# Edge passes in groups of four chunks: one one-hot instruction, one wait and four products in a row per group

**Profiler page.** How to read it: one execution, slowest core, us unless ns; L and a number is a source line. 1 busy time by engine, 2 the same in 40 slices (tenths; PEclk the granted TensorE clock), 3 DMA queues, 4 the chain that set the end, 5 groups by cost and what they waited for, 6 DMA issues and landing times. The chain is left out here.

```text
span 8950.1 us, 76412 instructions
## 1 busy us (share of the span) xinstructions
PE 6512.8 (73%) x23406; PEld 3748.9 (42%) x23406; DVE 4643.4 (52%) x10961; ACT 1002.3 (11%) x2285; POOL 3817.6 (43%) x3732
## 2 busy tenths in 40 slices
PE   2695687864857867748677968766787888886686
PEld 2474353324633333336443433245333322433575
DVE  8417436775235545552336477777354387355211
ACT  0111201111210010012122011112000000000121
POOL 0388304761517737715200037600475376574232
PEclk9998756666976566659885566677766999665898
DMA  0111122333613323326201114400233476332454
GB/s 24 35 39 11 39 103 74 106 90 94 177 50 105 105 61 105 105 58 171 80 15 59 76 51 108 96 17 6 80 105 84 123 210 185 93 105 63 160 161 131
DMA packets 335711, 796.84 MB, mean 89 GB/s; under 512 B 77773, under 2 KB 189364, under 8 KB 321146
## 3 DMA queue, kind: packets, MB, share of 16 engines
q0 software_dynamic: 202752, 490.97, 21.6%
q1 hardware_dynamic: 132563, 300.99, 9.8%
HBM read 714.20 MB, written 77.06 MB: 88 GB/s over the span
## 5 line engine op out<-in xcount | busy, mean ns | idle before, releaser
L1827 PE MATMUL bank<-arena 128*125 128x256 f32 (+3 forms) x5824 | 3011.4, 623 | 807.5 <-DMA arena<-TAB,arena 378.8
L1812 POOL DMA_INDIRECT arena<-TAB,arena x2080 | 1967.6, 946 | 1599.1 <-DMA TAB<-arena 962.3
L1827 PEld LDWEIGHTS bank<-arena 128*125 128x125 f32 x5824 | 1240.9, 263 | 2576.6 <-DVE arena L1845 841.7
L1865 DVE TENSOR_TENSOR arena<-bank,arena 125x256 f32 (+3 forms) x2912 | 1359.2, 467 | 1381.2 <-PE bank L1827 1233.7
L1812 POOL DMA_INDIRECT arena<-TABa,arena x832 | 806.1, 969 | 1629.2 <-SPq L138 1374.1
L1469 POOL DMA_INDIRECT REC<-arena x400 | 510.4, 1276 | 447.8 <-DVE arena L1667 326.2
L1845 DVE TENSOR_SCALAR arena<-arena 128x125 f32<-128x125 f32 x2080 | 669.2, 322 | 51.5 <-DMA TAB<-arena 51.4
L1111 PE MATMUL bank<-arena 128*128 128x256 f32 x2048 | 489.1, 396 | 137.5 <-DVE arena L1269 70.4
L1060 POOL DMA_INDIRECT SUM<-arena x192 | 307.0, 1599 | 629.1 <-DVE arena L1281 594.2
L1278 DVE TENSOR_TENSOR arena<-bank,arena 128x512 f32<-128x512 f32 x96 | 66.5, 692 | 928.5 <-PE bank L1125 928.5
L301 PE MATMUL bank<-arena 128*125 128x256 f32 (+2 forms) x1600 | 430.7, 427 | 160.4 <-issue 40.1
(11 more groups left out here) (466 smaller groups left out, 6498.5 us busy)
## 6 DMA issues: line engine op xcount, KB each, us to landing
arena<-L_ffn_pack SPq DMA_DIRECT2D x32, 2054.0 KB, 8.6
arena<-L_ffn_pack SPq DMA_DIRECT2D x64, 1026.0 KB, 5.6
arena<-TAB,arena POOLq DMA_INDIRECT x2080, 2.8
arena<-SLR SPq DMA_DIRECT2D x52, 500.0 KB
arena<-DLR SPq DMA_DIRECT2D x52, 500.0 KB
arena<-TABa,arena POOLq DMA_INDIRECT x832, 2.8
TAB<-arena SPq DMA_DIRECT2D x20, 625.0 KB
arena<-L_ffn_b SPq DMA_DIRECT2D x96, 128.0 KB, 5.5
```

Source lines behind the costliest of these rows:

```text
L1812: e.indirect_dma_start(out=m.G[k % RING][:, 0:m.width], out_offset=None, in_=m.table[:, :], in_offset=bass.IndirectOffsetOnAxis(ap=eidx[:, ...
L1827: e.matmul(ps[0:P, 0:m.full], m.S[k % SRING], m.G[k % RING], start=True, stop=True).then_inc(*put("pass_p", m.g, "summed", k))
L1865: e.tensor_tensor(o, banks.of(m.g, "added", k)[0:P, 0:m.full], o, ALU.add).then_inc(*put("pass_v", m.g, "added", k))
```

**Starting point.**

- time, median of 3 runs: 8953.26 us (8950.82 to 8959.1)
- profiled execution, its own time: 8951.91 us
- its span: 8950.1 us
- mean granted TensorE clock: 0.747
- TensorE matmul busy: 6512.8 us (73%)
- VectorE busy: 4643.4 us (52%)
- GpSimd busy: 3817.6 us (43%)
- ScalarE busy: 1002.3 us (11%)

**Task.**

```python
def _scatter_add(tgt, idx, src, axis=0):
    return tgt.at[idx].add(src)

def _segment_sum(src, seg, n):
    return jax.ops.segment_sum(src, seg, n)

x = -0.0003713 + 1 * jax.random.normal(jax.random.fold_in(_gk, 1), (3125, 256), jnp.float32)
src = jax.random.randint(jax.random.fold_in(_gk, 2), (50000,), 0, 3125, jnp.int32)
dst = jnp.minimum((3125 * jax.random.uniform(jax.random.fold_in(_gk, 3), (50000,)) ** 2.0).astype(jnp.int32), 49999)
_o = jnp.argsort(dst, stable=True)
src = src[_o]
dst = dst[_o]
```

**Change tried.** Gathers, one-hots, products and adds are now ordered by groups of four chunks, with 3 buffers of a group each (12 chunks) for rows and for one-hots. One VectorE instruction compares 4 x 125 columns with the four chunks' destinations; where edges have weights, a second one multiplies. TensorE waits once per group, for the last of its four rows, and then does four products into four banks. ScalarE copies a group's factors in one instruction. The gather remains one indirect DMA a chunk, and each add waits for the add before it rather than for VectorE's last instruction. The buffers of layers 1 and 3 move to the region of XN.

```diff
-    RING, SRING = 6, 4
-    PASSES = []
+    GR, RING = 4, 3
+    GROUPS = KC // GR
...
-            self.G = [at(ring + i * self.full, self.full, p=128) for i in range(RING)]
-            self.S = [at(ring + RING * self.full + i * P, P, p=128) for i in range(SRING)]
+            n = GR * self.full
+            self.G = [at(ring + i * n, GR, self.full, p=128) for i in range(RING)]
+            self.S = [at(ring + RING * n + i * GR * P, GR, P, p=128) for i in range(RING)]
...
     def pass_pool(e, m, ready=None):
         if ready:
             e.wait_ge(*of(*ready))
-        for k in range(KC):
-            if k >= RING:
-                e.wait_ge(*of(m.g, "summed", k - RING))
-            e.indirect_dma_start(out=m.G[k % RING][:, 0:m.width], out_offset=None, in_=m.table[:, :],
-                                 in_offset=bass.IndirectOffsetOnAxis(ap=eidx[:, k:k + 1], axis=0)).then_inc(
-                *land("pass_g%d" % (k % RING), m.g, "rows", k))
+        for n in range(GROUPS):
+            if n >= RING:
+                e.wait_ge(*of(m.g, "summed", n - RING))
+            for k in range(GR):
+                e.indirect_dma_start(out=m.G[n % RING][:, k, 0:m.width], out_offset=None, in_=m.table[:, :],
+                                     in_offset=bass.IndirectOffsetOnAxis(ap=eidx[:, n * GR + k:n * GR + k + 1], axis=0)
+                                     ).then_inc(*land("pass_g%d" % (n % RING), m.g, "rows", n))
 
     def pass_pe(e, m):
-        for k in range(KC):
-            ps, before = banks.take(m.g, "added", k)
-            if before:
-                e.wait_ge(*of(*before))
-            e.wait_ge(*of(m.g, "onehot", k))
+        for n in range(GROUPS):
+            if n == 0:
+                for i in range(8):
+                    if banks.held[i]:
+                        e.wait_ge(*of(*banks.held[i]))
+            if n > 1:
+                e.wait_ge(*of(m.g, "added", n - 2))
+            e.wait_ge(*of(m.g, "onehot", n))
             if m.heads:
-                e.wait_ge(*of(m.g, "extra", k))
-                e.wait_ge(*of(m.g, "weighed", k))
+                e.wait_ge(*of(m.g, "extra", n))
+                e.wait_ge(*of(m.g, "weighed", n))
             else:
-                e.wait_ge(*of(m.g, "rows", k))
-            e.matmul(ps[0:P, 0:m.full], m.S[k % SRING], m.G[k % RING], start=True, stop=True).then_inc(
-                *put("pass_p", m.g, "summed", k))
+                e.wait_ge(*of(m.g, "rows", n))
+            for k in range(GR):
+                ins = e.matmul(banks.aps[n % 2 * GR + k][0:P, 0:m.full], m.S[n % RING][:, k, :], m.G[n % RING][:, k, :],
+                               start=True, stop=True)
+                ins.then_inc(*put("pass_p", m.g, "summed", n, k))
...
     def pass_dve(e, m):
         offs = []
...
+        def onehot(n):
+            if n < GROUPS:
+                s, ks = m.S[n % RING], slice(n * GR, (n + 1) * GR)
+                if n >= RING:
+                    e.wait_ge(*of(m.g, "summed", n - RING))
+                ins = e.tensor_tensor(s, bcast(iotaL, GR), bcast(edl[:, ks], P, 2), ALU.is_equal)
+                if m.weight is not None:
+                    settle(e, ins, "pass_v")
+                    ins = e.tensor_tensor(s, s, bcast(m.weight[:, ks], P, 2), ALU.mult)
+                ins.then_inc(*put("pass_v", m.g, "onehot", n))
+
+        def weigh(n):
+            if m.heads and n < GROUPS:
+                c = m.width // m.heads
+                e.wait_ge(*of(m.g, "rows", n))
+                for k in range(GR):
+                    v = m.G[n % RING][:, k, 0:m.width].rearrange("p (h c) -> p h c", c=c)
+                    ins = e.tensor_tensor(v, v, bcast(m.factor[:, n * GR + k, :], c, 2), ALU.mult)
+                ins.then_inc(*put("pass_v", m.g, "weighed", n))
+
+        def add(n):
+            for j in range(GR):
+                k = n * GR + j
...
+                o = arena[0:P, bass.ds(offs[k % 16] + m.acc0, m.full)]
+                e.wait_ge(*of(m.g, "summed", n, j))
+                if k:
+                    e.wait_ge(*of(m.g, "sum", k - 1))
+                e.tensor_tensor(o, banks.aps[n % 2 * GR + j][0:P, 0:m.full], o, ALU.add).then_inc(
+                    *put("pass_v", m.g, "sum", k))
...
         e.wait_ge(*last("pass_v"))
         onehot(0)
         onehot(1)
-        for k in range(KC + 1):
-            onehot(k + 2)
-            if m.heads and k < KC:
-                weigh(k)
-            if k:
-                add(k - 1)
+        weigh(0)
+        for n in range(GROUPS):
+            onehot(n + 2)
+            weigh(n + 1)
+            add(n)
         e.wait_ge(*last("pass_v"))
```

More of the change, by code:

```diff
@@ L1795, in __init__ @@
             self.full = width + self.heads
-            self.G = [at(ring + i * self.full, self.full, p=128) for i in range(RING)]
-            self.S = [at(ring + RING * self.full + i * P, P, p=128) for i in range(SRING)]
+            n = GR * self.full
+            self.G = [at(ring + i * n, GR, self.full, p=128) for i in range(RING)]
+            self.S = [at(ring + RING * n + i * GR * P, GR, P, p=128) for i in range(RING)]
             self.acc = at(acc, T, self.full)
-            self.end = ring + RING * self.full + SRING * P
+            self.end = ring + RING * (n + GR * P)
     def pass_begin_dve(e, m):
@@ L1827, in pass_pe @@
-            e.matmul(ps[0:P, 0:m.full], m.S[k % SRING], m.G[k % RING], start=True, stop=True).then_inc(
-                *put("pass_p", m.g, "summed", k))
-    def pass_act(e, m):
[L1831 to L1835, removed]
+                e.wait_ge(*of(m.g, "extra", n))
+                e.wait_ge(*of(m.g, "weighed", n))
+            else:
+                e.wait_ge(*of(m.g, "rows", n))
@@ new lines, in pass_pe @@
+            for k in range(GR):
+                ins = e.matmul(banks.aps[n % 2 * GR + k][0:P, 0:m.full], m.S[n % RING][:, k, :], m.G[n % RING][:, k, :],
+                               start=True, stop=True)
+                ins.then_inc(*put("pass_p", m.g, "summed", n, k))
+            book.steps[m.g, "summed", n] = book.steps[m.g, "summed", n, GR - 1]
+        for i in range(8):
+            banks.held[i] = (m.g, "added", GROUPS - 2 + i // GR)
+    def pass_act(e, m):
+        for n in range(GROUPS):
+            if n >= RING:
+                e.wait_ge(*of(m.g, "summed", n - RING))
+            e.activation(m.G[n % RING][:, :, m.width:m.full], m.extra[:, n * GR:(n + 1) * GR, :], ACT.Copy).then_inc(
+                *put("pass_s", m.g, "extra", n))
@@ new lines, in weigh @@
+        def weigh(n):
[9 more added lines that the diff above has]
+                k = n * GR + j
+                if k % 16 == 0:
+                    offs[:] = [0] * 16 if e is count else nc.values_load_multi_w_load_instructions(
+                        etidi[0:1, k:k + 16], engines=(mybir.EngineType.DVE,), min_val=0, max_val=(T - 1) * m.full,
+                        skip_runtime_bounds_check_because="a tile's number, 0 to 24, times the width of a tile")[1]
+                o = arena[0:P, bass.ds(offs[k % 16] + m.acc0, m.full)]
[4 more added lines that the diff above has]
+                    *put("pass_v", m.g, "sum", k))
+            book.steps[m.g, "added", n] = book.steps[m.g, "sum", n * GR + GR - 1]
@@ L2266, in program @@
     c1ag = [at(C1B + 312 + i * 1000, 2, 500, p=128) for i in range(2)]
-    c1pass = {g: Pass(g, TAB, D, c1acc0, C1B + 2312, weight=ew) for g in ("c1a", "c1b")}
-    assert c1pass["c1a"].end <= Q0, c1pass["c1a"].end
+    c1pass = {g: Pass(g, TAB, D, c1acc0, XN0, weight=ew) for g in ("c1a", "c1b")}
+    assert c1pass["c1a"].end <= S0
     def table_sp(e, g, table, src, done):
@@ L2299, in conv_pe @@
         pass_pe(e, c1pass[g])
-        e.wait_ge(*of(g, "added", KC - 1))
+        e.wait_ge(*of(g, "added", GROUPS - 1))
         for ci, (n0, w) in enumerate(CH):
@@ L2426, in program @@
     d3ag = [at(D3 + 4360 + i * 1000, 2, 500, p=128) for i in range(2)]
-    d3R = D3 + 6360
-    d3pass = [Pass("d3a", TAB, D, d3acc0, d3R), Pass("d3c", TAB2, 512, d3acc0, d3R), Pass("d3e", TAB, D, d3acc0, d3R)]
-    assert d3pass[1].end <= Q0
+    d3pass = [Pass("d3a", TAB, D, d3acc0, XN0), Pass("d3c", TAB2, 512, d3acc0, XN0), Pass("d3e", TAB, D, d3acc0, XN0)]
+    assert d3pass[1].end <= 18900
     def l3_gnn_sp(e):
```

**Forecast.** GpSimd's gathers were taken to pace every pass, at 1.25 us a chunk, unchanged. Added tails of 12 us (four plain 256-wide passes), 3 us (512-wide) and 7 us (two GAT) sum to 22 us slower: 8974 us, range 8952 to 9008.

**Outcome.** Slower: a run takes 1.0% more time than it did.

The changed kernel takes 9047.18 us (median of 6 runs, 9040.82 to 9051.45), beside 8955.27 us for the kernel before (median of 6). The ratio is 1.0103, with a 95% interval of 1.009 to 1.0116: slower by 92 us.

What follows compares the result with a forecast made beforehand.

Steps and rivals of the forecast that it cites:

- The middle of each pass should not move: Middle of all seven passes: gathers stay one a chunk, spaced 1.25 us, so no time is added there.
- VectorE's and TensorE's work per group fits in 5.0 us: Per group of four chunks: VectorE some 4.7 us in a GAT pass, TensorE 4.8 to 4.9 us at its slow clock.
- The forecast's sum for VectorE in a GAT pass: GAT pass, per group: one-hot, four weighings, four adds with waits and loading of offsets, some 4.7 us.
- Work behind the last gather, 22 us over seven passes: Pass ends: four products wait for the last row; 12 us plain 256-wide, 3 us 512-wide, 7 us GAT, slower.
- The full TensorE clock behind the last gathers: Pass tails: at full clock a product takes 0.68 us, leaving about 10 us, 8963 us; no chance of its own.
- Danger of the GAT passes falling behind on TensorE: GAT passes: slower still if they trail their gathers, TensorE's slack being 0.1 to 0.2 us a group; no chance given.

**Why the prediction was wrong.**

The main cause of the measured 92 us is that the new one-hot instruction keeps the gathers back. The gathers of the seven passes are GpSimd's, 416 a pass, and they pace each pass: 0.95 us each and 0.30 us between two. The one-hot of 4 x 125 columns compares two operands that both lie in SBUF, for 0.67 us; in layer 1 a multiply of the same kind follows. A gather that starts with more than 0.13 us of one left takes 0.82 us plus what is left of it, up to 1.45 us. In the changed kernel all gathers together are busy 92.5 us longer (2866.2 against 2773.7 us): 80 us of it under one-hots and multiplies, 12 to 13 under the attention's weighings, which now come four in a row. With the one-hots alone built by chunk again, 67 of the 92 us went.

- **"The middle of each pass should not move", because there is still one gather a chunk and no wait of GpSimd's is changed.** This is the step that failed. The prediction counted GpSimd's instructions and took their duration as fixed. Summed over the passes, the time from the third gather to the last grew from 3628.1 to 3712.7 us, so by 84.6 us, about 12 us a pass, where nothing was expected. With one-hots built by chunk again and all the rest of the change left in, 67 us of the longer gathers went and the kernel was 31 us slower than before instead of 92; in that run's trace 24 us more lay behind the last gathers and 19 us more in the middle of the passes (11 of them in the GAT passes), and the rest of the program was 11 us shorter. One extra instruction a group with two SBUF operands, put into that kernel, brought 77 us back; with one of the operands read from PSUM it cost nothing (9057.08 against 8974.52 us). And the new one-hot alone, without any grouping of waits and products, made the kernel before 183 us slower.
- **VectorE's and TensorE's work per group fits in 5.0 us.** It did fit, and that was no help. The forecast's sum for VectorE in a GAT pass was added wrong: 0.7 for the one-hot, 1.68 for four weighings, 1.72 for four adds and 0.84 for the waits before them is 4.9 us even without the loading of offsets, not 4.7. The one-hot was forecast at 0.7 us and took 0.67. TensorE did not become the limit: in the 100 us from 3500 on its matmuls were busy 58.6 us after, 74.2 before. What was missing is that an instruction of an engine with time to spare can still lengthen one of the engine that sets the pace. The profile before had a hint that the two engines affect each other: in the 512-wide pass 307 of the 412 one-hots of one chunk began 0.5 to 0.6 us into a gather and took 0.43 us, beside 0.28 us at most other places.
- **Work behind the last gather, 22 us over seven passes.** The mechanism was right: in every pass four products instead of one follow the landing of the last row, and they take 3.2 to 3.9 us, where the one took 1.1 to 1.2. From the last gather's start to the end of the last add it took 71.9 us in all before and 93.9 us after, 22.0 us more. That the sum agrees so closely is in part luck. The growth is 2.7 to 3.1 us in the four plain 256-wide passes, as forecast (3 us). It is 1.2 us in the 512-wide one (forecast 3), whose last rows happened to land 1.5 us sooner than before, and 4.2 to 5.0 us in the two GAT passes, those with attention factors (forecast 3.5).
- **The full TensorE clock behind the last gathers, as the way to end at 8963 us.** It did not come to that: at 0.68 us a product four would take 2.7 us, and they took 3.2 to 3.9.
- **Danger of the GAT passes falling behind on TensorE.** It was named as the way to end slower still and did not come: GpSimd's idle time there was 1627.3 us after, 1629.2 us before.
- **The sum.** 84.6 us in the middle of the passes and 22.0 us behind them is 106.6 us; the spans of the two profiled executions differ by 90.4 us. The rest of the program was therefore 16 us shorter in the execution after. It was 10 to 18 us shorter in the profiled executions of all four further kernels too. All five are compared with the one profile of the kernel before, whose execution took 8951.91 us, near the median of its runs. The cause is open.

The Trainium skill states the rule that was overlooked. Its page "SBUF — State Buffer", section "Who interferes with whom", says that a VectorE instruction with two SBUF inputs contends with a GpSimd instruction that reads SBUF, through a read interface that both share. These gathers read their row numbers from SBUF, and the traces agree: 1.32 us for a gather under two SBUF operands, 0.95 us under one from SBUF and one from PSUM. That it is the read of the row numbers that is held up was not tested by itself. The same section reports that a `tensor_tensor` was not seen to stall a DMA that GpSimd issues; for an indirect one this case measures the opposite.

**What to carry to other kernels.**

Where GpSimd's indirect DMAs set the pace, look at what VectorE runs over their starts: merging small one-operand instructions into a long one with two SBUF operands saves time of an engine that has time to spare, and can lengthen each gather it meets. Reading one operand from PSUM avoided it here (8974.52 against 9057.08 us). Merging waits also defers work to the end of a stage: with four chunks a group, each pass gained 1 to 5 us behind its last gather.

**What the runs showed of the hardware.**

- Only a gather's first 0.13 us was sensitive here. A two-SBUF-operand instruction that ended within it, or began after it, left the gather at 0.95 us; one that was running already and lasted longer was waited for, and the gather ended 0.82 us after it. VectorE was held up in turn: a one-hot that started in the first 0.02 us of a gather took 0.70 us, not 0.67. One that had started up to 0.03 us ahead of the gather took 0.71 to 0.74 us, and the gather kept its 0.95 us.
- Not only instructions with two SBUF tensors were involved. With four tensor-scalar one-hots in a row (one SBUF tensor and pointers to scalars) the plain passes' gathers took 0.952 us in the mean, and one a chunk at regular places 0.946 us.
- In the 100 us from 3500 on TensorE's granted clock was 0.74 in the mean after the change, with its matmuls busy 58.6 us, and 0.70 before it, with 74.2 us. A matmul of 256 columns took 534 ns in the mean, after 611 (3450:3850). TensorE stood idle longer there (171.3 us, 163.1 of them for rows, where it was 83.7 us before), so the gain did not show in the time.
